# The values' products and their copies one step ahead in an attention and expert kernel: two in step zero, none in step seven

## What was changed

The values' product n is made in step n-1 in place of step n, except that step 0 makes both 0 and 1; step 7 makes none. ScalarE's copies follow the same list. Before, product 1 and its copy stood at the head of step 1, ahead of the transposes and their copies; now no step has them there. The number of products, copies and bytes is the same, and so is each batch's number of places in the list; the places from step 0 to step 7 move by one at most points, and PSUM banks with them.

```diff
+def values_at(s):
+
+    return [0, 1] if s == 0 else [s + 1] if s + 1 < PAIRS else []
...
     for s in range(PAIRS):
-        if s == 1:
-            jobs.append(("vh", s))
         if s >= 1:
             jobs += two("turn", s - 1)
         if s + 1 < PAIRS:
             jobs += two("scores", s + 1)
         if s == 0 and second:
             jobs.append(("rrank", 0))
-        if s != 1:
-            jobs.append(("vh", s))
+        jobs += [("vh", n) for n in values_at(s)]
         if s + 2 < PAIRS:
             jobs.append(("qk", s + 2))
...
                 for s in range(PAIRS):
-                    if s == 1:
-                        copy_vh(b, s)
                     if s >= 1:
                         copy_et(b, 2 * s - 2)
                         copy_et(b, 2 * s - 1)
-                    if s != 1:
-                        copy_vh(b, s)
+                    for n in values_at(s):
+                        copy_vh(b, n)
                     if s + 2 < PAIRS:
                         copy_qk(b, s + 2)
```

## The computation

```python
# attention, per batch: x (8, 256, 128), 16 heads of 64
sim = jnp.einsum('bhid,bhjd->bhij', q, k)
sim = jnp.where(causal_mask, mask_value, sim)
attn = jax.nn.softmax(sim.astype(jnp.float32), axis=-1)
out = jnp.einsum('bhij,bhjd->bhid', attn, v)
adj = jnp.clip(attn + eye, 0.0, 1.0)
deg = jnp.sum(adj, axis=-1, keepdims=True)
feats = v
for l in range(2):
    h = feats @ gnn_w[l] + gnn_b[l]
    h = jnp.einsum('bij,bjd->bid', adj, h) / deg
    feats = jax.nn.gelu(h + feats, approximate=False)
out = out + feats @ lin_w + lin_b
return layer_norm(out @ Wo, gamma_out)
# experts, per row
w = top 2 of sigmoid(xf @ Wg), scaled to a sum of one
out = (silu(xf @ Ws1) * (xf @ Ws3) @ Ws2 + sum over experts of w * silu(xf @ We1) * (xf @ We3) @ We2) / 3
return x + attention(xn) + out
```

## The kernel as it stood

| what | before |
|---|---|
| time, median of 3 (lowest to highest) | 625.25 us (625.15 to 626.92) |
| time of the profiled execution | 625.76 us |
| span of the profiled execution | 624.0 us |
| TensorE matmuls busy | 550.6 us, 88% of the span |
| VectorE busy | 469.0 us, 75% |
| ScalarE busy | 432.4 us, 69% |
| GpSimd busy | 272.1 us, 44% |
| mean granted clock of TensorE | 0.984 of full speed |
| chain that ended last | PE 42%, DVE 23%, ACT 14%, issue 13%, POOL 7% |

### Profiler output for the unedited kernel

The page is one execution under the profiler, slowest core; times in us unless marked ns, Lnnn a source line. Parts: engine busy times, 40 slices in busy tenths (PEclk is TensorE's granted clock), DMA queues, the critical chain, the costliest instruction groups (busy, mean ns, idle before and its releaser), DMA issues.

```text
span 624.0 us, 13799 instructions
## 1 busy us (share of the span) xinstructions
PE 550.6 (88%) x4574; PEld 493.6 (79%) x4574; DVE 469.0 (75%) x1525; ACT 432.4 (69%) x1247; POOL 272.1 (44%) x195
## 2 busy tenths in 40 slices
PE   3789777797799999999999999999999999999754
PEld 3678667686688989798988989788888989888643
DVE  4799976876767776777767778678676786767985
ACT  4687654597478876887568875777857876599631
POOL 3454850278942444014611255024350246837860
PEclk9999997999799999999999999999999999999998
DMA  7424000011023214013040221203131130114201
GB/s 234 149 74 86 19 1 2 9 60 45 9 77 93 69 44 120 9 51 99 18 123 10 77 73 48 85 19 102 44 97 33 51 99 18 35 28 110 73 1 35
DMA packets 51989, 37.90 MB, mean 61 GB/s; under 512 B 6224, under 2 KB 49616, under 8 KB 51664
## 3 DMA queue, kind: packets, MB, share of 16 engines
q1 hardware_dynamic: 49296, 32.04, 18.3%
q0 software_dynamic: 2048, 4.20, 2.4%
q10 hardware_dynamic: 576, 0.79, 0.4%
HBM read 25.73 MB, written 9.18 MB: 56 GB/s over the span
## 4 chain that ended last, share of the span: by engine, by line
PE 42%; DVE 23%; ACT 14%; issue 13%; POOL 7%; DMA 0%; DVEq 0%; POOLq 0%; ACTq 0%
ACT work L776 6%; PE psum L1473 5%; PE psum L1475 4%; PE psum L1474 4%; PE psum L1599 4%; POOL rows L649 4%; PE psum L1584 3%; DVE negmax L1044 3%; PE psum L1504 3%; DVE work L1041 3%; PE psum L1592 3%; PE psum L1560 2%; PE psum L1510 2%; PE psum L1562 2%; PE psum L1561 2%
## 5 line engine op out<-in xcount | busy, mean ns | idle before, releaser
L776 ACT ACTIVATE work<-work,negmax 128x128 f32<-128x128 f32 (+1 forms) x256 | 114.1, 450 | 36.6 <-DVE negmax L1044 36.4
L1064 DVE COPY_PREDICATED work<-ident,D 128x512 f32<-128x512 uint32 x64 | 54.4, 850 | 22.1 <-issue 21.9
L1560 PE MATMUL psum<-vh,et 128*128 128x130 f32 x256 | 51.9, 284 | 19.4 <-ACT vh L786 9.1
L1056 DVE TENSOR_TENSOR of_t_lo<-psum,of_t_hi 128x512 fp32r<-128x512 f32 x64 | 42.8, 689 | 27.5 <-ACT of_t_hi L851 27.3
L708 POOL TENSOR_TENSOR vh<-vh,mx 128x1024 f32<-128x1024 f32 x16 | 40.1, 2506 | 53.2 <-DVE mx L1079 53.1
L631 POOL TENSOR_TENSOR rstd<-var_eps,minus_half 128x2 f32<-128x2 f32 x7 | 5.0, 712 | 128.9 <-DVE var_eps L982 128.9
L1560 PEld LDWEIGHTS psum<-vh,et 128*128 128x128 f32 x256 | 38.8, 190 | 25.7 <-issue 15.1
L851 ACT CAST of_t_hi<-psum 128x512 fp32r<-128x512 f32 x64 | 36.0, 589 | 32.8 <-PE psum L1599 32.7
L781 ACT COPY et<-psum 128x384 f32<-128x384 f32 x128 | 56.0, 500 | 0.4 <-PE psum L1556 0.4
L1041 DVE CUSTOM_DVE_ANT_0 work<-psum,mask 128x256 f32<-128x256 f32 x128 | 53.7, 419 | 0.0
L1556 PE MATMUL psum<-ident,work 128*128 128x128 f32 x384 | 52.6, 273 | 1.0 <-DVE work L1064 1.0
(11 more groups left out here) (238 smaller groups left out, 1862.5 us busy)
## 6 DMA issues: line engine op xcount, KB each, us to landing
blk<-in_L_ffn_We SPq DMA_DIRECT2D x117, 128.0 KB, 2.2
xb<-xs SPq DMA_DIRECT2D x39, 64.0 KB, 1.8
ys_rows<-yb SPq DMA_DIRECT2D x39, 64.0 KB, 1.6
xs<-f SPq DMA_DIRECT2D x2, 1024.0 KB, 5.6
x_in<-in_L_attn_x SPq DMA_DIRECT2D x8, 128.0 KB, 2.2
res<-yx SPq DMA_DIRECT2D x7, 128.0 KB
blk<-res SPq DMA_DIRECT2D x7, 128.0 KB
out<-blk SPq DMA_DIRECT2D x7, 128.0 KB, 1.9
```

What stands on the lines that cost most here:

```text
L776: nc.scalar.activation(e, e, ACT.Exp, bias=negmax[:, h, t:t + 1], scale=1.0, accum_out=D[:, h, t:t + 1]).then_inc(sem["exp_done"], 1)
L1056: V.tensor_tensor(of_t[1][:, p % STACKS, :], bank("stack", p, b.kind), plain(of_t[0][:, p % STACKS, :]), ALU.subtract).then_inc(sem["stack ...
L1064: V.copy_predicated(ex[:, r:r + 2, 0:3:2, :], ident[:].bitcast(U32).unsqueeze(1).unsqueeze(1).to_broadcast([P, 2, 2, P]), bc(D[:, 2 * p:2 ...
L1560: pe.matmul(dst[:, 0:VHW], et[:, i, 0:P], vh[:, 0, i, :], start=True, stop=True)
```

## Timing with the edit

About level: a run takes 0.45% less time than it did.

The changed kernel takes 623.04 us (median of seven executions, 622.49 to 623.62) against 625.25 us before (median of seven): a ratio of 0.9955 with a 95% interval of 0.994 to 0.997, or 2.2 us less. The profiled execution took 623.11 us, with a span of 621.4 us instead of 624.0 us.

The account below looks back on a forecast made before the run. The prediction took TensorE to run almost without a gap through a middle batch's eight steps, so only its idle time could change. Terms 4.4 + 1.5 - 1.4 = 4.5 us less gave 620.8 us, range 617.5 to 625.0 us.

Parts of the forecast that it names:

- Step 7 gains: First layer of step 7: with the last value copied a step earlier, it starts about 0.55 us sooner.
- It gains so in all eight batches: First layer of step 7, over eight batches: the sooner start saves 4.4 us in total.
- the other waits for a value: First layer's waits for values above 0.68 us apiece: 3.7 us, to go in part, counted as 1.5 us.
- Step 0 costs: Step 0, TensorE's extra 0.78 us product against 0.59 us idle: up to 0.2 us lost in seven batches, 1.4 us.
- The strongest way to the other side: Step 0: second value's copy delays pair 1's exponentials about 0.6 us, pacing through step 7; about 629 us; slower overall 0.12.

## Review

### Why the prediction came out at twice the gain

The prediction was 620.8 us, 4.5 us less than before, with a range of 617.5 to 625.0 us. The kernel measured 623.04 us: faster, within the range, with half of the gain. Below, a step is what a batch does for one pair of heads, and the first layer is TensorE's product of a pair's attention weights with the values.

The main cause of the measured outcome is step 7 of the later batches. Before, ScalarE there copied a value between the weights' copies and the load of its next function table; with that one value made and copied in step 6 and all else as before, the kernel took 623.12 us against 625.92 us beside it, and each middle batch 72.87 us in place of 73.36 us, the same as under the whole change. (The totals prove less than the batches: in that run's profile 0.94 us came in the second batch, 0.73 us of it ahead of the moved value.) The whole change adds two terms that cancel: making value 1 in step 0 costs 0.47 us per middle batch, and a move of GpSimd's add of the values' bias, which nobody had foreseen, gives 0.46 us back. That the kernel came out faster at all was in part luck: with values 1 and 7 moved and that add left in its place the kernel took 627.08 us against 625.43 us.

Point by point:

- **Step 7 gains about 0.55 us per batch, since ScalarE's copy of 0.62 us leaves the path.** The wait and the copy were the right ones: 0.49 us in a middle batch. The rows of before give 367.53 - 367.05 = 0.48 us, not 0.55 us, since the value's copy began at 366.91 us, before the weights' copies had ended. The first layer itself begins 0.92 us sooner, behind the first of the two weights' copies and not both; the rest of that is lost where TensorE waits 0.28 us for VectorE's copy of an expert block's output, which comes 44.20 us into the batch in both kernels.
- **It gains so in all eight batches, 4.4 us.** This term was mis-sized: the third batch gave 0.44 us, the four middle ones 0.49 us each, the last 0.27 us, and the first and second nothing, 2.7 us in all by the trace. In the first batch VectorE sets the end: it is busy 29.2 of the 30 us from 50 to 80 us in either kernel, as the two rows behind this list show, and the batch ended at 99.31 us before and 99.30 us after. In the second batch step 0 costs most at first: step 1's first layer begins 16.00 us into it in place of 14.08 us. TensorE's granted clock is 0.50 there from 102 to 109 us, value 1's product takes 107.52 - 106.24 = 1.28 us, and the product for the hidden layer comes behind it; VectorE's copy of the expert ranks follows the hidden layer, and the scores that need that copy's bank wait 1.99 us in place of 0.81 us. At step 8 the first layer is still 0.22 us late (48.72 against 48.50 us), and the batch ends 0.03 us later in all.
- **Of the other waits for a value, 3.7 us, about 1.5 us go too.** This step failed. Every wait of the first layer for a value went, 9.1 us in all, but the scores' waits for VectorE's split of the queries and keys rose from 2.0 to 4.6 us and the first layer's idle time with no named releaser from 0.8 to 6.7 us. A wait that disappears from the list is not time off the end. A middle batch gained its 0.49 us with 2.57 us of listed idle time of TensorE before and 2.45 us after.
- **Step 0 costs up to 0.2 us, since TensorE makes one more product, 0.78 us against 0.59 us of idle time.** The cost is real and was mis-sized, by the wrong engine: 0.47 us per middle batch with value 1 moved alone. ScalarE's second copy delays the copy of the queries and keys of pair 2 and the exponentials of pair 1, and TensorE then waits 0.55 us for the scores' operand.
- **The strongest way to the other side was that this delay sets the pace up to step 7,** for 629 us. Up to step 7 it did: with value 1 moved alone every batch from the third on lost 0.44 to 0.47 us, and the kernel took 631.14 us against 625.92 us. In the changed kernel the delay ended in step 4, because GpSimd's add had moved: with the whole change and the add held back again, a middle batch took the 73.36 us of before. (That kernel took 623.58 us in all, since its first batch was 1.8 us shorter: TensorE ran fast sooner there, which no run puts on the hold.)
- **Not foreseen: the add.** It waits for values 0 to 3, and so the change starts it a step sooner. Before, it began 0.07 us ahead of a negation of 128 x 4 numbers on VectorE, which then took 2.13 us in place of 0.17 us; VectorE came late to the expert block, and TensorE waited for a bank. With nothing but that add held until the negation was done, the kernel before took 623.97 us against 625.92 us, and a middle batch 72.90 us in place of 73.36 us. With values 1 and 7 moved and the add left, step 7's gain and step 0's cost cancelled, at 73.34 us per middle batch.

The view by stretches of the kernel before (busy us of TensorE, weight loads, VectorE, ScalarE and GpSimd, granted clock, DMA share, GB/s):

```profile
50.00:80.00 30.00, 23.70 (x193) 20.09 (x194) 29.20 (x77) 21.48 (x61) 18.03 (x9) 1.00 0.18 36
```

And of the changed kernel:

```profile
50.00:80.00 30.00, 26.97 (x190) 23.29 (x191) 29.22 (x77) 21.16 (x60) 18.02 (x9) 0.83 0.18 36
```

The changed kernel's TensorE lost clock in this stretch, 0.83 in the mean against 1.00, and it cost nothing: VectorE did the same 77 instructions in the same time.

What the negation met fits the Trainium skill, "SBUF — State Buffer", section "SBUF: two separate sides": GpSimd and VectorE share one pair of ports as an exclusive lock, and whichever starts first keeps it for its whole instruction, where VectorE's instruction is in a two-port mode or has two inputs in SBUF. The trace agrees in the times: the add began at 344.07 us, the negation at 344.14 us, and they ended at 346.25 and 346.27 us. In which mode the negation ran no row shows.

### What to carry to other kernels

Price a moved step batch by batch: a gain counts only in those batches whose end that engine sets, and here the first was bound by VectorE and the second lost in step 0 what it gained later. When a change makes an input ready sooner, look at every engine that waits for that input, and at what its instruction will then run beside; here such a shift was worth nearly as much as the whole change, 0.46 against 0.49 us in a middle batch. Look through a trace for the longest of a small instruction's durations, not its mean: here a median of 0.17 us with a maximum of 2.1 us pointed to a collision, and one added wait on GpSimd's side took it away.

### What the runs showed of the hardware that was not expected

A VectorE instruction of 128 x 4 numbers takes 0.17 us alone and 2.13 us beside a GpSimd add of 2.18 us that began 0.07 us sooner. With the add held until that negation was done, it began at 343.63 us and ran beside the first of VectorE's two instructions for the expert block's hidden values (one input in PSUM), at 345.42 us, which kept its 0.42 us.

TensorE's granted clock can fall in one kernel and not in its near twin: in the first batch of the changed kernel it was 0.50 from 64 to 75 us, where before it was 1.00. TensorE had been less busy in the ten us ahead (8.71 us from 55 to 65 us against 9.68 us before), but with value 7 moved alone the clock was 0.72 in the mean from 64 to 70 us after 9.94 busy us, so that the cause stays open. It cost nothing there, but in the last batch of the kernel before with the add held, 10 us at 0.50 came with a loss of 1.24 us. And the moment from which TensorE's first products ran fast differed between two profiled executions: the same products took 0.28 us from 12.77 us on in one and 0.41 us up to 15.02 us in the other, and the first batch ended 1.8 us apart, more than any one term of a batch in this study. So totals within 2 us of each other are better compared by the lengths of their batches.
